# A decoder layer on one core: stacks filled by two transfers instead of four, bulk loads spread over the steps, setup on two queues, and new orders of all engines

## What was changed

The scratch for k gets two more parts, a second copy of the first two (`parts_again`), so that one transfer with overlapping windows fills all of the 72 k rows; each stack is then filled by two transfers. The split parts of q and k get two buffers. The last 24 batches of x are no longer one load: ctx, mask and x each come four batches at a time, in separate steps (`bulk_load`). The setup's loads are split between the queues of SyncE and ScalarE, x of the first two batches comes first, the relative rows are loaded into one stack buffer and copied to the other, the factor 8**-0.5 moves into ScalarE's bias operation, and some constants are made in another order, some of them inside the steps. ScalarE runs one exponential at its start. The order of calls in the step of every engine is new, and the lags with it.

```diff
...
-STEPS = [(t, t) for t in range(-1, B + 10)]
+STEPS = [(t, t) for t in range(-2, B + 9)]
...
-ONES, POOL_CONST = 2, 17
-REL_SPLIT, V_BIAS, DVE_CONST = 6, 14, 19
+STACKS = 2
+GROUP = 4
+CTX_TURN, MASK_TURN, X_TURN = 0, 2, 1
+ONES, IDENT, V_AUG_S, POOL_CONST = 2, 5, 14, 17
+REL_SPLIT, SCALED, QK_BIAS, V_BIAS, DVE_CONST = 6, 7, 12, 15, 17
...
-X_CUTS = (0, 2, 8, B)
+X_FIRST = (0, 2, 8)
 WARM, WARM_BATCHES = 4, 4
 BIASED = (0, 1, 2, 3)
-STACK_LOADS = 3 * len(REL_PAIRS) + 2
+STACK_LOADS = 2 * len(REL_PAIRS) + 2
...
+        def rel_rows(eng, st, lag):
+            if st.of("S", lag) != 0:
+                return
+            eng.wait_ge(sems["rel_out"], 16)
+            rel = scratch_rel.rearrange("o (d h) t -> o d (h t)", d=HD)
+            row = QK_ROWS
+            for q_part, k_parts in REL_PAIRS:
+                rows = slice(row, row + k_parts * HD)
+                row += k_parts * HD
+                eng.dma_start(stack_k["S"][rows, 0, :], rel[0:k_parts].rearrange("o d n -> (o d) n"))\
+                    .then_inc(sems["stack_ready0"], 16)
+                eng.dma_start(stack_q["S"][rows, 0, :],
+                              rel[PARTS + q_part].unsqueeze(0).to_broadcast([k_parts, HD, H * S]))\
+                    .then_inc(sems["stack_ready0"], 16)
+        def rel_copies(eng, st, lag):
+            if st.of("S", lag) != 1:
+                return
+            eng.wait_ge(sems["stack_ready0"], 16 * STACK_LOADS)
+            for n in range(1, STACKS):
+                for stack in (stack_k, stack_q):
+                    eng.dma_start(stack["S"][QK_ROWS:A_ROWS["S"], n, :], stack["S"][QK_ROWS:A_ROWS["S"], 0, :])\
+                        .then_inc(sems["stack_ready1"], 16)
         block = es.enter_context(nc.Block())
...
-            def load_x(n):
-                load(x_all[:, X_CUTS[n]:X_CUTS[n + 1], :], xs[:, X_CUTS[n]:X_CUTS[n + 1], :], f"x_loaded{n}")
+            load(x_all[:, 0:X_FIRST[1], :], xs[:, 0:X_FIRST[1], :], "x_loaded_first0")
             load(relw[:], rel_w, "rel_loaded")
             load(relc[:], rel_const, "rel_loaded")
-            load(w_qkv["S"][:], w_self, "qkv_loaded")
             load(col[:], cols, "qkv_loaded")
-            load_x(0)
-            load(w_o["S"][:], w_out_s, "attn_loaded")
-            load(w_o["X"][:], w_out_x, "attn_loaded")
-            load(bo[:], bo_rows, "attn_loaded")
-            load(w_qkv["X"][:], w_cross, "attn_loaded")
-            load_x(1)
-            load(w_raw[:, 0:2, :], w_ffn, "ffn_loaded")
-            load(w_raw[:, 2, :], w_down, "ffn_loaded")
             sp.wait_ge(sems["dve_const"], REL_SPLIT)
             sp.dma_start(scratch_rel.rearrange("o r t -> r o t"), rel_parts[:].rearrange("r o n t -> r (o n) t"))\
                 .then_inc(sems["rel_out"], 16)
             sp.wait_ge(sems["pool_const"], ONES)
             for a in "SX":
                 sp.dma_start(stack_k[a][A_ROWS[a]:A_ROWS[a] + M_ROWS, :, :].rearrange("r p (h t) -> r (p h) t", h=H),
-                             ones_bf[0:M_ROWS, :].unsqueeze(1).to_broadcast([M_ROWS, 2 * H, S]))\
-                    .then_inc(sems["stack_ready"], 16)
-            sp.wait_ge(sems["rel_out"], 16)
-            rel = scratch_rel.rearrange("o (d h) t -> o d (h t)", d=HD)
-            row = QK_ROWS
-            for q_part, k_parts in REL_PAIRS:
-                rows = slice(row, row + k_parts * HD)
-                row += k_parts * HD
-                sp.dma_start(stack_k["S"][rows, :, :],
-                             rel[0:k_parts].rearrange("o d n -> (o d) n").unsqueeze(1)
-                             .to_broadcast([k_parts * HD, 2, H * S])).then_inc(sems["stack_ready"], 16)
-                for p in range(2):
-                    sp.dma_start(stack_q["S"][rows, p, :],
-                                 rel[PARTS + q_part].unsqueeze(0).to_broadcast([k_parts, HD, H * S]))\
-                        .then_inc(sems["stack_ready"], 16)
+                             ones_bf[0:M_ROWS, :].unsqueeze(1).to_broadcast([M_ROWS, STACKS * H, S]))\
+                    .then_inc(sems["stack_ready0"], 16)
...
+            def parts_again(a, st, lag):
+                b = st.of(a, lag)
+                if b is None:
+                    return
+                sp.wait_ge(sems["part2_" + a], done(b))
+                scratch_free(a, b)
+                sp.dma_start(scratch[a][b % 2][2 * PARTS:].rearrange("o r t -> r o t"),
+                             qk_parts[a][:, b % 2, 1, 0:PARTS - 1, :]).then_inc(sems["parts_again_" + a], 16)
...
-                b = st.of(a, lag)
-                if b is None:
-                    return
+                b = st.of(a, lag)
+                if b is None:
+                    return
+                sp.wait_ge(sems["parts_again_" + a], done(b, 16))
                 sp.wait_ge(sems["parts_out_" + a], done(b, 16))
-                if b >= 2:
-                    sp.wait_ge(sems["score_b_" + a], done(b - 2, CH))
-                parts = scratch[a][b % 2].rearrange("o (d h) t -> o d (h t)", d=HD)
-                sp.dma_start(stack_q[a][0:QK_ROWS, b % 2, :],
-                             parts[0:PARTS].rearrange("o d n -> (o d) n").unsqueeze(1)
-                             .to_broadcast([PARTS * HD, PARTS, H * S]))\
-                    .then_inc(sems[f"stack_in_{a}{b % 2}"], 16)
-                for n in range(PARTS):
-                    sp.dma_start(stack_k[a][PARTS * HD * n:PARTS * HD * (n + 1), b % 2, :],
-                                 parts[PARTS:].rearrange("o d n -> d o n"))\
-                        .then_inc(sems[f"stack_in_{a}{b % 2}"], 16)
+                if b >= STACKS:
+                    sp.wait_ge(sems["score_b_" + a], done(b - STACKS, CH))
+                parts = scratch[a][b % 2].rearrange("o (d h) t -> (o d) (h t)", d=HD)
+                rows = PARTS * HD
+                windows = bass.AP(parts.tensor, parts.offset + rows * H * S,
+                                  [[HD * H * S, PARTS], [H * S, rows], [1, H * S]])
+                sp.dma_start(stack_q[a][0:QK_ROWS, b % STACKS, :],
+                             parts[0:rows].unsqueeze(0).to_broadcast([PARTS, rows, H * S]))\
+                    .then_inc(sems[f"stack_in_{a}{b % STACKS}"], 16)
+                sp.dma_start(stack_k[a][0:QK_ROWS, b % STACKS, :], windows)\
+                    .then_inc(sems[f"stack_in_{a}{b % STACKS}"], 16)
...
-                n = st.of("X", GROUP_LAG)
-                if n is None or n % GROUP:
-                    return
-                batches = slice(n, n + GROUP)
-                sp.dma_start(ctxT[:, batches, :], ctx[batches].rearrange("b d s -> d b s"))\
-                    .then_inc(sems[f"ctx_loaded{n // GROUP % 2}"], 16)
-                sp.dma_start(mask_in[:, batches, :], mask[batches].rearrange("b s t -> s b t"))\
-                    .then_inc(sems[f"mask_loaded{n // GROUP % 2}"], 16)
+                sp.dma_start(stack_q[a][r:r + M_ROWS, b % STACKS, :], neg_maxT[a][:])\
+                    .then_inc(sems[f"max_in_{a}{b % STACKS}"], 16)
+            def bulk_load(st, lag):
+                t = st.of("X", lag)
+                if t is None:
+                    return
+                group, turn = divmod(t, GROUP)
+                batches = slice(group * GROUP, (group + 1) * GROUP)
+                if turn == CTX_TURN:
+                    sp.dma_start(ctxT[:, batches, :], ctx[batches].rearrange("b d s -> d b s"))\
+                        .then_inc(sems[f"ctx_loaded{group % 2}"], 16)
+                elif turn == MASK_TURN:
+                    sp.dma_start(mask_in[:, batches, :], mask[batches].rearrange("b s t -> s b t"))\
+                        .then_inc(sems[f"mask_loaded{group % 2}"], 16)
+                elif turn == X_TURN and batches.stop + GROUP < B:
+                    batches = slice(batches.stop + GROUP, batches.stop + 2 * GROUP)
+                    sp.dma_start(x_all[:, batches, :], xs[:, batches, :])\
+                        .then_inc(sems[f"x_loaded{group % 2}"], 16)
...
-                if st.of("S", 2) == 0:
-                    load_x(2)
-                group_load(st)
-                store(st, 10)
+                parts_again("S", st, 0)
                 parts_out("S", st, 0)
-                stack_in("X", st, 4)
+                rel_copies(sp, st, 0)
                 max_in("X", st, 5)
                 stack_in("S", st, 0)
                 parts_out("X", st, 3)
+                parts_again("X", st, 3)
                 max_in("S", st, 1)
+                bulk_load(st, 0)
+                store(st, 7)
+                stack_in("X", st, 3)
...
             variance("S", START, 0)
             negate_mean("S", START, 0)
             inverse_std("S", START, 0)
             normalise("S", START, 0)
-            pool.wait_ge(sems["dve_const"], DVE_CONST)
-            add_shift("S", START, 0)
+            identity(ident_bf)
+            identity(ident_h)
+            const(pool.memset(round16[:], ROUND16))
```

(216 more changed lines are left out.)

138 lines of the change are left out of this document (67 added, 71 removed).

## The program it belongs to

```python
x = x + _L0_attn_ref(_layernorm(x), ...)            # scores = q k^T * 8**-0.5 + bias[i - j]; softmax; @ v; @ w_out
x = x + _L0_xattn_ref(_layernorm(x), ctx, ctx, mask_BxSxS2_ik0, ...)   # scores = -1e9 where mask == 0
x = x + _L0_ffn_ref(_layernorm(x), ...)

def _bitlinear(x, w):                               # in the feed-forward net
    return jnp.einsum('bsi,oi->bso', _act_quant(x), _weight_quant(w))
gate = jax.nn.silu(_bitlinear(x, w_gate))
return _bitlinear(gate * _bitlinear(x, w_up), w_down)
```

## Baseline

| | before |
|---|---|
| median time | 495.81 us |
| the profiled execution: time, span | 489.5 us, 487.6 us |
| busy: PE, DVE, ACT, POOL | 400.6, 387.3, 360.7, 327.3 us |
| share of the span: PE, DVE, ACT, POOL | 82%, 79%, 74%, 67% |
| transfers | 63.08 MB, 129 GB/s in the mean |
| first and last start of the closing feed-forward residual | 114.5 us, 485.3 us |

### Its profile

How to read it: one execution, slowest core, us unless ns; L and a number is a source line. 1 busy time by engine, 2 the same in 40 slices (tenths; PEclk the granted TensorE clock), 3 DMA queues, 4 the chain that set the end, 5 groups by cost and what they waited for, 6 DMA issues and landing times. The chain is left out here.

```text
span 487.6 us, 17986 instructions
## 1 busy us (share of the span) xinstructions
PE 400.6 (82%) x5405; PEld 313.3 (64%) x5436; DVE 387.3 (79%) x1922; ACT 360.7 (74%) x961; POOL 327.3 (67%) x917
## 2 busy tenths in 40 slices
PE   1336188889999999998999898999999988886862
PEld 1224156777878777877777777877777876663530
DVE  6235146679999999998999898999999988987643
ACT  0313156789999999988999898999988987876452
POOL 6322436778888888877888787888878865654130
PEclk9999779999999999999999999999999999999675
DMA  6333535645465456455645564566456654322010
GB/s 194 83 110 99 161 76 148 189 133 136 137 179 140 133 161 176 126 135 152 178 131 138 148 176 133 135 156 178 129 135 156 171 136 112 96 77 75 6 30 11
DMA packets 81138, 63.08 MB, mean 129 GB/s; under 512 B 56530, under 2 KB 70610, under 8 KB 81042
## 3 DMA queue, kind: packets, MB, share of 16 engines
q1 hardware_dynamic: 81042, 61.92, 46.9%
HBM read 46.47 MB, written 14.88 MB: 126 GB/s over the span
## 5 line engine op out<-in xcount | busy, mean ns | idle before, releaser
L824 DVE CUSTOM_DVE_ANT_0 biased<-bank,mask_bias 128x128 bf16<-128x128 f32 x512 | 112.9, 285 | 13.2 <-PE bank L1049 12.6
L829 DVE TENSOR_REDUCE neg_max_S<-bank 128x4 f32<-128x512 f32 x128 | 85.5, 675 | 32.4 <-PE bank L1049 31.8
L549 ACT ACTIVATE probs_S<-bank 128x512 f32<-128x512 f32 x128 | 72.7, 598 | 14.6 <-PE bank L1069 14.6
L549 ACT ACTIVATE probs_X<-bank 128x512 f32<-128x512 f32 x128 | 72.5, 592 | 11.4 <-PE bank L1069 10.6
L1049 PE MATMUL bank<-stack_k_S,stack_q_S 120*128 120x128 bf16 x512 | 51.3, 226 | 15.3 <-DMA stack_k_S<-scratch_S 14.9
L1049 PE MATMUL bank<-stack_k_X,stack_q_X 72*128 72x128 bf16 x512 | 45.3, 222 | 13.1 <-DMA stack_k_X<-scratch_X 10.6
L1049 PEld LDWEIGHTS bank<-stack_k_S,stack_q_S 120*128 120x128 bf16 x512 | 39.5, 104 | 23.7 <-issue 15.5
L1069 PEld LDWEIGHTS bank<-stack_q_X,stack_k_X 74*128 74x128 bf16 x512 | 40.6, 99 | 16.5 <-issue 1.7
L1069 PE MATMUL bank<-stack_q_X,stack_k_X 74*128 74x128 bf16 x512 | 51.0, 222 | 0.0
L1066 PE MATMUL bank<-ident_bf,mask_bias 128*128 128x512 bf16 x128 | 50.3, 393 | 0.5 <-DMA stack_q_X<-neg_maxT_X 0.5
L1049 PEld LDWEIGHTS bank<-stack_k_X,stack_q_X 72*128 72x128 bf16 x512 | 32.2, 98 | 17.9 <-DVE neg_max_S L829 14.4
(11 more groups left out here) (166 smaller groups left out, 1175.7 us busy)
## 6 DMA issues: line engine op xcount, KB each, us to landing
stack_q_S<-scratch_S SPq DMA_DIRECT2D x32, 288.0 KB
stack_k_S<-scratch_S SPq DMA_DIRECT2D x96, 96.0 KB
stack_q_X<-scratch_X SPq DMA_DIRECT2D x32, 288.0 KB
stack_k_X<-scratch_X SPq DMA_DIRECT2D x96, 96.0 KB
scratch_S<-qk_parts_S SPq DMA_DIRECT2D x32, 192.0 KB, 3.2
scratch_X<-qk_parts_X SPq DMA_DIRECT2D x32, 192.0 KB, 2.6
ctxT<-ctx SPq DMA_DIRECT2D x8, 256.0 KB, 3.4
mask_in<-mask SPq DMA_DIRECT2D x8, 256.0 KB, 4.0
```

Of the source, the lines that this page charges most:

```text
L549: act.activation(probs[a][:, c, :], bank_b[c % 2][:, :], ACT.Exp).then_inc(sems["exp_" + a], 1)
L824: last = dve.tensor_tensor_reduce(biased[:, c, hh, :], quarter(bank_a[c % 2], hh), mask_bias[:, b % 2, :], -1.0, -2.0 * BIG, ALU.add, ALU.min,
L829: dve.tensor_reduce(neg_max[a][:, first_head(c):first_head(c) + 2 * HC - 1:2], bank_a[c % 2][:, :].rearrange("i (h j) -> i h j", h=HC), AX ...
```

## A guess before measuring

The matrix unit was taken to set the pace in the middle of the run. Gains of 2 us in the steady part, 16 us in the fill and 0 in the drain took 495.8 to 478 us, range 468 to 489 us.

## Timing with the edit

The kernel now needs 66.8% more time.

The changed kernel takes 822.41 us (median of 11 runs, 819.52 to 825.41); the kernel before, run beside it, takes 495.28 us. The ratio is 1.668, with a 95% interval from 1.662 to 1.675: slower by two thirds. Some executions of any of these kernels fall into a slower state; ratios and intervals are of the executions outside of it.

The account below looks back on a forecast made before the run.

Parts of the forecast that it names:

- the term for DMA in the middle of the run: Middle of the run: 64 KB more scratch writes per attention and batch meet DMA engines busy 0.56 of the time; cost nothing.
- The matrix unit sets the pace: Middle of the run: matrix unit busy 95.65 of 100 us at clock 1.00, so only a few per cent idle time can be won.
- The gain in the fill: Fill: setup, earlier ternary weights and split bulk loads, overlapping a little, save 16 us together.
- The part for setup: Fill: two queues, x first and late constants moved back bring the first scores from 31.36 to about 25 us, saving 6 us.
- The ternary weights: Fill: the vector engine computes them a step earlier, while idle before the first scores, saving up to 5 us.
- the bulk loads: Fill: x, ctx and mask loaded four batches at a time in separate steps, not ahead of a scratch write, save about 8 us.
- 2 us for the whole steady part: Steady part: the new order wins at most the few per cent of matrix-unit idle time, counted as 2 us.
- its other side: Fill: stack reads awaiting two writes and SyncE's extra copies add DMA round trips; only 8 us remain, 488 us; within 2%: 0.20.

## Looking back

### Why the prediction was wrong

The prediction was 478 us, with 468 to 489 us as its range; the time is 822.41 us.

**The main cause: each stack load runs on 3 of the 16 DMA engines.** The change writes both loads of a stack with an outermost size of 3 (three copies of 24 rows for q, three windows of 24 rows for k). While one runs, the DMA share is 0.19 at 74 GB/s; in a busy microsecond of the old loads it was 0.72 at 242 GB/s. In the trace's packets, three rows of 4 KB were under way at once for 90% of the time with any. With the two dimensions exchanged, so that 24 is outermost, and nothing else touched, twelve at once was the commonest number, and the kernel took 498.59 us, a ratio of 0.999 (0.994 to 1.003) to the kernel before. So the order of two dimensions in two access patterns accounts for all of the loss. With the k load alone exchanged it took 678.4 us, in one run. The slow loads do their harm through the writes behind them: a 192 KB write to scratch landed 9.3 or 9.6 us after its issue instead of 3.2 or 2.6, SyncE waited for it before it issued the next loads, and a step took 21.2 us instead of 12.0.

The Trainium skill has this rule, in "DMA: Bandwidth & Descriptors", section "Why a DMA increments its semaphore by 16 and not by 1": a transfer is spread over the largest number of engines, up to 16, that divides the slowest dimension (of more than one element) of both patterns. By it the new loads get 3 engines and the mended ones 12. The traces agree with both numbers, by the three and the twelve packets at once, and for the new loads by the DMA share (0.19 x 16 = 3.0).

**The step that failed** is the term for DMA in the middle of the run, set at nothing ("I give them nothing"). The prediction weighed only the 64 KB more that each attention writes for a batch, against a mean DMA share of 0.56; the two rewritten loads of each stack had no term at all, and it did not ask how many engines a transfer can use. In the runs those loads cost 324 us: that is what exchanging their dimensions brought back, with the 64 KB still written. The diff showed the 3 as the leading dimension of both loads. A low mean share even hid the trouble: after the change it fell to 0.29, with three engines as the bottleneck and 13 idle for much of the time.

**"The matrix unit sets the pace"** was right of the kernel before (95.65 of 100 us busy), but bounded only what could be won. After the change it was busy for 65.57 of 100 us, and the loads set the pace. Its clock went down with it: the granted clock over 300 to 400 us was 0.81, a mean of stretches at 2.4 GHz (1.00 from 312 to 316 us) and at 1.2 GHz (0.50 from 319.5 to 321 us, after a wait of 4.18 us for a load). PE's busy time rose from 400.6 to 506.5 us with the same 5405 matmuls, and with the mended loads it was 402.2 us again, at a clock of 1.00 over 300 to 400 us.

**The gain in the fill**, forecast as 16 us, shows once the loads are mended: the first closing residual came at 101.8 instead of 114.5 us, 12.7 us earlier. The part for setup (6 us) was over-sized: the first scores started at 28.2 us instead of 31.36, not at 25. The ternary weights were done by 27.8 us, before the first scores, as said. In the stretch from 48 to 60 us that the bulk loads had emptied, the matrix unit was busy for 8.83 us instead of 2.73. The three parts were not tested apart, so how much each brought is not shown.

**"2 us for the whole steady part"**, a gain, had the wrong sign even with mended loads. In the traces a step took 12.58 us instead of 11.96, 19 us over 31 steps, and ate the gain of the fill. The trace of the kernel before is of a quick execution (489.5 us, with a median of 495.81), so this is probably too much; from the medians measured side by side (498.59 and 497.60 us) and the 12.7 us of the fill an estimate is (12.7 + 1.0) / 31 = 0.44 us a step. The prediction had named this mechanism as its other side, SyncE waiting for DMA round trips, but only for the fill and only up to 488 us. From 150 to 400 us SyncE waited 90.8 us for two writes to land, each behind a pair of loads, where the kernel before waited 1.6 us for any landing. The matrix unit waited 19.4 us for transfers, where it had waited 6.9; the largest part of the rise is its wait for the rows of negated maxima, which SyncE also issues. With half of the bytes in the stack loads of both kernels these waits fell to 0.5 us and to none, the step to 11.52 and 11.64 us, and the changed kernel was 12.5 us faster than the old one treated alike (465.62 against 478.11 us by medians, each run of the one below each run of the other). The traces put this into the fill: the first closing residual came at 95.7 us against 115.1, while the steps differ by little.

What stays open: whether another SyncE order would keep the gain of the fill at full loads. The one that was tried, with the cross-attention loads behind the next write, ended SyncE's waits for landings and made the kernel slower, 600.7 us: the matrix unit then waited up to 4.7 us at a time for those loads, 51.8 us from 150 to 400 us. Why the later issue costs a step of 15.4 us is not shown. No run left out the 64 KB more of writes, so their part in the longer step is open too.

### What to carry to other kernels

Before costing a transfer by its bytes, read the outermost dimension of both of its patterns: a leading broadcast and a leading window of 3 ran on 3 engines here, and merging four transfers into two made the kernel slower than with the four. Look at the DMA share in a microsecond where only that transfer runs (0.19 here), since the share over the middle of the run fell, from 0.56 to 0.29, when a few engines became the bottleneck. And ask of a shorter queue order which landing each issue now waits for, and what was put ahead of that write.

### What the runs showed that was not expected

A write that is spread over many engines landed as late as the most loaded of them: in one place of the trace 832 of its packets ran in 2 us and the last 224 only 5.5 us later, behind the rows of two loads. In the median 192 KB landed after 9.3 and 9.7 us behind loads on three engines, and after 3.8 and 4.2 us behind the same bytes with the mended loads (from 150 to 400 us). With the loads still on three engines, an order of SyncE that took its waits for landings from 100.7 to 0.7 us brought next to nothing, 802.51 us (one run) instead of 822.41: the matrix unit's waits for the loads went from 71.4 to 91.5 us, and SyncE waited for the engines instead. And the old kernel, with its matrix unit busy for 95.65 of 100 us, still ran at 0.973 of its time (0.965 to 0.981) when its stack loads were halved.
